# Two normalisations moved to GpSimd and done in place, with re-made instruction lists

**Profile.** How to read it: one execution, slowest core, us unless ns; L and a number is a source line. 1 busy time by engine, 2 the same in 40 slices (tenths; PEclk the granted TensorE clock), 3 DMA queues, 4 the chain that set the end, 5 groups by cost and what they waited for, 6 DMA issues and landing times.

```text
span 909.5 us, 21089 instructions
## 1 busy us (share of the span) xinstructions
PE 842.7 (93%) x7856; PEld 611.8 (67%) x7856; DVE 732.2 (81%) x1724; ACT 688.2 (76%) x1433; POOL 346.1 (38%) x813
## 2 busy tenths in 40 slices
PE   7998899999999999999998999999999999997872
PEld 6776666787567875686766876677766765675541
DVE  4766799878987889878887789888898899877971
ACT  3867787689877888778895788877887798787443
POOL 3000120077304561144630466116720385377276
PEclk9999999999999999999999999999999999999995
DMA  8010034202441123501145011530124124310441
GB/s 246 25 35 12 25 106 139 61 3 71 128 135 43 37 70 111 148 11 49 48 139 141 24 36 38 165 92 26 59 83 115 50 80 120 111 43 25 132 115 35
DMA packets 101220, 71.18 MB, mean 78 GB/s; under 512 B 9216, under 2 KB 100224, under 8 KB 101120
## 3 DMA queue, kind: packets, MB, share of 16 engines
q1 hardware_dynamic: 99392, 68.80, 25.9%
q10 hardware_dynamic: 1728, 1.05, 0.4%
HBM read 44.38 MB, written 25.17 MB: 76 GB/s over the span
## 4 chain that ended last, share of the span: by engine, by line
PE 73%; DVE 10%; POOL 4%; DMA 4%; SPq 3%; ACT 3%; issue 2%; ACTq 0%; DVEq 0%; POOLq 0%
PE ps L759 9%; PE ps L761 8%; PE ps L760 8%; PE ps L765 5%; PE ps L764 5%; PE ps L763 5%; PE ps L734 3%; PE ps L736 3%; PE ps L820 3%; PE ps L823 3%; PE ps L732 2%; PE ps L847 2%; PE ps L844 2%; PE ps L738 2%; DVE x L1077 2%; SPq L608 2%
## 5 line engine op out<-in xcount | busy, mean ns | idle before, releaser
L905 ACT ACTIVATE ps<-ps,bias_half 128x256 f32<-128x256 f32 (+2 forms) x448 | 237.6, 536 | 97.0 <-PE ps L765 76.4
L682 POOL TENSOR_TENSOR prob_lo<-prob_t 128x512 f16<-128x512 f32 x128 | 131.9, 1042 | 282.6 <-ACT prob_t L941 282.3
L759 PE MATMUL ps<-state_hi,w_hi 128*128 128x256 f16 (+2 forms) x528 | 162.8, 308 | 18.0 <-DVE run_lo L1046 10.4
L761 PE MATMUL ps<-state_lo,w_hi 128*128 128x256 f16 (+2 forms) x528 | 161.9, 307 | 0.0
L760 PE MATMUL ps<-state_hi,w_lo 128*128 128x256 f16 (+2 forms) x528 | 161.7, 306 | 0.0
L905 ACT ACTIVATE gate_g<-ps,bias 128x512 f32<-128x512 f32 (+2 forms) x176 | 100.3, 570 | 33.0 <-PE ps L765 24.7
L1032 DVE SCALAR_TENSOR_TENSOR ps<-ps,tanh_c 128x512 f32<-128x512 f32 (+2 forms) x176 | 96.0, 546 | 26.8 <-ACT tanh_c L916 25.9
L765 PE MATMUL ps<-run_lo,w_hi 128*128 128x256 f16 (+2 forms) x384 | 116.3, 303 | 0.0
L764 PE MATMUL ps<-run_hi,w_lo 128*128 128x256 f16 (+2 forms) x384 | 116.2, 303 | 0.0
L763 PE MATMUL ps<-run_hi,w_hi 128*128 128x256 f16 (+2 forms) x384 | 116.1, 302 | 0.0
L1097 DVE TENSOR_REDUCE row_max<-ps 128x4 f32<-128x512 f32 x128 | 86.6, 684 | 16.9 <-PE ps L823 16.7
(11 more groups left out here) (109 smaller groups left out, 2242.4 us busy)
## 6 DMA issues: line engine op xcount, KB each, us to landing
x_res<-in_x SPq DMA_DIRECT2D x32, 256.0 KB, 3.3
key_stack<-kept_key_hi SPq DMA_DIRECT2D x64, 128.0 KB, 2.5
query_stack<-kept_query_hi SPq DMA_DIRECT2D x64, 128.0 KB, 2.7
out<-result SPq DMA_DIRECT2D x32, 256.0 KB, 2.4
x_in<-in_x_t SPq DMA_DIRECT2D x29, 256.0 KB, 3.0
kept_key_hi<-key_hi SPq DMA_DIRECT2D x32, 128.0 KB, 2.2
kept_key_lo<-key_lo SPq DMA_DIRECT2D x32, 128.0 KB, 2.3
key_stack<-kept_key_lo SPq DMA_DIRECT2D x32, 128.0 KB, 2.8
```

Source lines behind the costliest of these rows:

```text
L682: pool.tensor_tensor(prob_lo[:, b, :, :], prob_t[:, b, :, :], prob_hi[:, b, :, :], ALU.subtract).then_inc(S["prob_lo_done"], 1)
L759: pe.matmul(o, w_hi[:, 0, w, :], columns(src_hi, u), start=True, stop=False)
L761: mm = pe.matmul(o, w_hi[:, 0, w, :], columns(src_lo, u), start=False, stop=t == 0)
L905: act.activation(dst, gate_bank(g, u, i), ACT.Tanh, bias=bc[:, w:w + 1], scale=scale).then_inc(S["gate_act"], 1)
```

**Old kernel.**

| what | before |
| --- | --- |
| median of 3 runs | 914.45 us (912.9 to 916.24) |
| profiled execution's own time | 912.48 us |
| its span | 909.5 us |
| mean granted PE clock | 0.98 |
| PE busy | 842.7 us (93%) x7856 |
| DVE busy | 732.2 us (81%) x1724 |
| ACT busy | 688.2 us (76%) x1433 |
| GpSimd (POOL) busy | 346.1 us (38%) x813 |
| DVE first normalisation (L1077) | 43.5 us, 128 of 403 ns |
| ACT second normalisation (L951) | 52.6 us, 128 of 486 ns |
| GpSimd `prob_lo` (L682) | 131.9 us, 128 of 1042 ns |
| GpSimd inverse root, the power (L671) | 64.9 us, 64 of 1015 ns |
| DVE low halves from PSUM, 128x512 (L1086) | 685 ns each |
| chain that ended last, by engine | PE 73%, DVE 10%, POOL 4%, DMA 4%, SPq 3%, ACT 3% |

**Reference program.**

```python
def _layernorm(x, axis=-1, eps=1e-05):
    m = jnp.mean(x, axis=axis, keepdims=True)
    v = jnp.var(x, axis=axis, keepdims=True)
    return (x - m) / jnp.sqrt(v + eps)

def L0(x, adj, Wg0, bg0, Wg1, bg1, Wih, Whh, bih, bhh):
    h = relu(einsum('ts,bsh->bth', adj, x @ Wg0 + bg0))
    h = relu(einsum('ts,bsh->bth', adj, h @ Wg1 + bg1))
    for p in range(1, 5):              # windows of p steps: an LSTM, its last state
        nw = T // p                    # overwrites step p-1 of each window
        last = lstm_last(Wih[p-1], Whh[p-1], bih[p-1], bhh[p-1],
                         h[:, :nw*p, :].reshape(B*nw, p, H))
        h = h.at[:, arange(nw)*p + (p-1), :].set(last.reshape(B, nw, H))
    return h

def L1(h, W, adj):                     # 4 heads of 32, mask from adj
    q, k, v = split(h @ W)
    scores = einsum('bhid,bhjd->bhij', q, k) / sqrt(32) + where(adj == 0, -inf, 0)
    return merge(einsum('bhij,bhjd->bhid', softmax(scores), v))

# x: (128, 128, 128) f32, that is 128 batch items of 128 steps x 128 features
x = _layernorm(x + L0(x, adj, ...))
x = _layernorm(x + L1(x, W, adj))
```

**Change tried.** GpSimd gets both normalisations of groups 0 to 6, each as four `tensor_scalar` of 128x128 on `x1`, in place; in group 7 the first stays on DVE and the second on ACT, the inverse roots come from `bn_aggr` on DVE and fewer GpSimd steps, and half of the `prob_lo` items go to DVE. The residual sum y is written to `x1` in SBUF instead of back into its PSUM bank, so that the bank is free after y. `z` and `result` go: the second residual sum is written into `x1` too, and the store reads `x1`. `gate_g` and `tanh_c` have one buffer for each of the two chains instead of four, so the second unit of a chain waits for the first; `u0` and `u1` become one `u`. `h2` is laid out by quads, so that a unit's 512 columns are contiguous. The lists of all engines are re-made.

```diff
+EITHER = {"x1": (("x1_done_pool", "x"), ("x1_done_dve", "x")), "out": (("out_done_pool", "r"), ("out_done_act", "r")),
+          "prob_lo": (("prob_lo_pool", "e"), ("prob_lo_dve", "e")), "root1": (("rstd_done1", "b"), ("rstd_done1", "n"))}
+
+
+def done_by(what, g, *at):
+
+    for sem, letter in EITHER[what]:
+        if (g, letter, *at) in COUNT.get(sem, {}):
+            return sem, COUNT[sem][g, letter, *at]
...
     elif kind == "o":
-        sem, last = "x1_done", (g, "x", *at)
+        sem, last = "y_done", (g, "y", *at)
...
-        u0 = sb("u0", [P, 2, QB, D], F32)
+        u = sb("u", [P, 2, QB, D], F32)
         h1_t = sb("h1_t", [P, 2, QB, T], F32)
-        u1 = sb("u1", [P, 2, QB, D], F32)
-        h2_hi = sb("h2_hi", [P, CHAINS, T, CB], F16)
-        h2_lo = sb("h2_lo", [P, CHAINS, T, CB], F16)
...
+        h2_hi = sb("h2_hi", [P, NQ, T, QB], F16)
+        h2_lo = sb("h2_lo", [P, NQ, T, QB], F16)
...
-        gate_g = sb("gate_g", [P, NQ, W], F32)
+        gate_g = sb("gate_g", [P, STATES, CHAINS, W], F32)
...
-        tanh_c = sb("tanh_c", [P, NQ, W], F32)
+        tanh_c = sb("tanh_c", [P, STATES, CHAINS, W], F32)
...
-        z = sb("z", [P, 2 * QB, D], F32)
-        result = sb("result", [P, 2 * QB, D], F32)
...
+        def second(u):
+
+            return UNITS[u][0] == 1 and UNITS[u][3] > 0
...
             def store(g, q):
-                sp.wait_ge(S[OUT_DONE], after(OUT_DONE, g, "r", q))
-                sp.dma_start(out_quads[g, q], quad(result, q % 2)).then_inc(out_stored[q % 2], 16)
+                sem_name, count = done_by("out", g, q)
+                sp.wait_ge(S[sem_name], count)
+                sp.dma_start(out_quads[g, q], quad(x1[:, g % 2], q)).then_inc(out_stored[q], 16)
...
+            def root_of_moments(n):
+                def go(g, q):
+                    i, piece = int(n) - 1, "nN"[int(n) - 1]
+                    cut = slice(q * QB, (q + 1) * QB)
+                    pool.wait_ge(S["moments_done" + n], after("moments_done" + n, g, "oO"[i], q))
+                    pool.tensor_tensor(minus_mean[:, i, cut], moments[:, i, cut, 0], minus_one[:], ALU.mult)
+                    pool.tensor_scalar(var_own[:, i, cut], moments[:, i, cut, 1], 1.0, EPS, ALU.mult,
+                                       ALU.add).then_inc(S["eps_done" + n], 1)
+                    pool.wait_ge(S["eps_done" + n], after("eps_done" + n, g, piece, q))
+                    pool.tensor_tensor(rstd[:, i, cut], var_own[:, i, cut], minus_half[:],
+                                       ALU.pow).then_inc(S["rstd_done" + n], 1)
...
+            def normalise(n):
+                def go(g, q):
+                    i = int(n) - 1
+                    pool.wait_ge(S["rstd_done" + n], after("rstd_done" + n, g, "bB"[i], q))
+                    for b in range(QB):
+                        r = q * QB + b
+                        ins = pool.tensor_scalar(x1[:, g % 2, r, :], x1[:, g % 2, r, :], minus_mean[:, i, r:r + 1],
+                                                 rstd[:, i, r:r + 1], ALU.add, ALU.mult)
+                    ins.then_inc(S["x1_done_pool" if n == "1" else "out_done_pool"], 1)
                 return go
...
             def residual(g, q, m):
 
-                last = quad_before(g, q, 2)
-                if last and m == 0:
-                    pool.wait_ge(S[OUT_DONE], after(OUT_DONE, last[0], "r", last[1]))
                 pool.wait_ge(S["mix_evac"], after("mix_evac", g, "m", q, m))
-                pool.tensor_tensor(z[:, (q % 2) * QB + 2 * m:(q % 2) * QB + 2 * m + 2, :],
-                                   mixed[:, m, :, :].rearrange("p (b h) d -> p b (h d)", b=2),
-                                   x1[:, g % 2, q * QB + 2 * m:q * QB + 2 * m + 2, :], ALU.add).then_inc(S["z_done"], 1)
-
-            run("POOL", {"b": inverse_root("1"), "B": inverse_root("2"), "e": prob_low, "m": residual})
+                pair = x1[:, g % 2, q * QB + 2 * m:q * QB + 2 * m + 2, :]
+                pool.tensor_tensor(pair, mixed[:, m, :, :].rearrange("p (b h) d -> p b (h d)", b=2), pair,
+                                   ALU.add).then_inc(S["z_done"], 1)
...
+            run("POOL", {"b": inverse_root("1"), "B": inverse_root("2"), "n": root_of_moments("1"),
+                         "N": root_of_moments("2"), "x": normalise("1"), "r": normalise("2"), "e": prob_low,
+                         "m": residual})
...
-                src_hi, src_lo = (h2_hi, h2_lo) if p == 1 else (state_hi, state_lo)
+                in_hi, in_lo = ((h2_hi[:, u, :, :], h2_lo[:, u, :, :]) if p == 1
+                                else (columns(state_hi, g, u), columns(state_lo, g, u)))
...
-                pe.wait_ge(S["prob_lo_done"], after("prob_lo_done", g, "e", q, 2 * m + 1))
+                for b in range(2 * m, 2 * m + 2):
+                    sem_name, count = done_by("prob_lo", g, q, b)
+                    pe.wait_ge(S[sem_name], count)
...
-                if i == G_ and shared_slot(g, u):
-                    act.wait_ge(S["input_done"], after("input_done", g - 1, "a", LAST[c]))
+                if i == G_ and second(u):
+                    act.wait_ge(S["input_done"], after("input_done", g, "a", u - 1))
...
-                dst = gate_g[:, slot(u), 0:n] if i == G_ else gate_bank(g, u, i)
+                dst = own(gate_g, g, u) if i == G_ else gate_bank(g, u, i)
...
             def cell_tanh(g, u):
 
-                n, c = size(u), chain(u)
-                if shared_slot(g, u):
-                    act.wait_ge(S["hidden_done"], after("hidden_done", g - 1, "u", LAST[c]))
+                if second(u):
+                    act.wait_ge(S["hidden_done"], after("hidden_done", g, "u", u - 1))
                 name, piece = ("input_done", "a") if UNITS[u][1] == 0 else ("cell_done", "d")
                 act.wait_ge(S[name], after(name, g, piece, u))
-                src = gate_bank(g, u, I_) if UNITS[u][0] == 1 else cell[:, c, 0:n]
-                act.activation(tanh_c[:, slot(u), 0:n], src, ACT.Tanh, scale=0.5).then_inc(S["tanh_done"], 1)
+                src = gate_bank(g, u, I_) if UNITS[u][0] == 1 else own(cell, g, u)
+                act.activation(own(tanh_c, g, u), src, ACT.Tanh, scale=0.5).then_inc(S["tanh_done"], 1)
...
-                act.wait_ge(S["offset_done2"], after("offset_done2", g, "B", q))
+                act.wait_ge(S["offset_done2"], after("offset_done2", g, "N", q))
...
-                    ins = act.activation(result[:, at, :], z[:, at, :], ACT.Identity, bias=offset[:, r:r + 1],
+                    r = q * QB + b
+                    ins = act.activation(x1[:, g % 2, r, :], x1[:, g % 2, r, :], ACT.Identity, bias=offset[:, r:r + 1],
                                          scale=rstd[:, 1, r:r + 1])
-                ins.then_inc(S["out_done"], 1)
+                ins.then_inc(S["out_done_act"], 1)
...
-                dve.tensor_tensor((u0 if k == 0 else u1)[:, q % 2, :, :],
+                dve.tensor_tensor(u[:, q % 2, :, :],
...
                 dve.wait_ge(S["turned_mm"], after("turned_mm", g, "o", q))
-                y = bank(g, "o", q).rearrange("p (b d) -> p b d", b=QB)
-                dve.scalar_tensor_tensor(out=y, in0=y, scalar=0.5, in1=quad(x_res, q), op0=ALU.mult,
+                if g > 1:
+                    dve.wait_ge(out_stored[q], 16 * (g - 1))
+                dve.scalar_tensor_tensor(out=quad(x1[:, g % 2], q), in0=bank(g, "o", q).rearrange("p (b d) -> p b d", b=QB),
+                                         scalar=0.5, in1=quad(x_res, q), op0=ALU.mult,
...
 
             def moments_of(n):
                 def go(g, q):
                     i = int(n) - 1
-                    src, at = ((bank(g, "o", q).rearrange("p (b d) -> p b d", b=QB), 0) if n == "1" else (z, q % 2))
                     if n == "1":
                         dve.wait_ge(S["y_done"], after("y_done", g, "y", q))
                     else:
                         dve.wait_ge(S["z_done"], after("z_done", g, "m", q, 1))
                     for b in range(QB):
-                        ins = dve.bn_stats(stats[:, i, q * QB + b, :], src[:, at * QB + b, :])
+                        ins = dve.bn_stats(stats[:, i, q * QB + b, :], x1[:, g % 2, q * QB + b, :])
...
                 return go
 
+            def aggregate(n):
+                def go(g, q):
+                    i = int(n) - 1
+                    dve.wait_ge(S["stats_done" + n], after("stats_done" + n, g, "bB"[i], q))
+                    for b in range(QB):
+                        ins = dve.bn_aggr(moments[:, i, q * QB + b, :], stats[:, i, q * QB + b, :])
+                    ins.then_inc(S["moments_done" + n], 1)
+                return go
+
             def normalise(g, q):
 
-                if g > 1:
-                    dve.wait_ge(S["z_done"], after("z_done", g - 2, "m", q, 1))
-                dve.wait_ge(S["rstd_done1"], after("rstd_done1", g, "b", q))
+                sem_name, count = done_by("root1", g, q)
```

(128 more changed lines are left out.)

494 lines of the change are left out of this document (231 added, 263 removed).

**Effect.** The kernel now needs 2.9% less time.

The changed kernel takes 888.1 us (median of 4 runs, 885.86 to 888.96), the one before 913.67 us on the same chip: a ratio of 0.9714, 95% interval 0.9685 to 0.9742, 2.9% faster. The forecast was 905.5 us.

A forecast was written before the change was run, and what follows sets the result against it. The prediction took PE to bound the kernel, busy 105.62 of 110 us in the steady stretch. Its terms, 5 + 2 + 4 - 2 = 9 us off 914.5, gave 905.5 us, range 896 to 916.

The forecast's parts named there:

- the two moved normalisations: Some 38 us off DVE and 46 off ACT; PE's direct waits on the first, 4.0 and 2.7 us, shrink: perhaps 5 us gained.
- the `h2` layout: In the matmuls on h2: contiguous columns bring 288 of them from 389 to 379 ns, 2.9 us at most, counted as 2.
- the last group: At the end, PE waits up to 7.8 us for prob_lo; half those items on DVE and shorter inverse roots give some 4 us.
- Work taken off DVE and ACT pays only where PE waits for it: Steady stretch: PE is the bound, so few of the some 38 and 46 us moved lie on its path.
- The costs: Waits for the shared gate_g and tanh_c, the single u and longer normalisation latency: about 2 us lost.
- the case for a slower kernel: GpSimd pieces cost 1 us, not 0.37; PE stalls two or three us in each of seven groups: about 925 us; slower 0.13.

**Why the prediction was wrong.**

It had the direction right and the size wrong: 9 us of gain were forecast and 25.6 measured (913.67 to 888.1 us).

**The step that failed: the new lists had no term in the sum.** The prediction priced the two moved normalisations, the `h2` layout and the last group, and put the re-made lists of the engines at nothing; it named PE's list only as something that GpSimd's latency might upset. The main cause of the larger gain is that the lists were re-made. With the old lists, the moved and in-place normalisations took 921.52 us, 0.7% more than before, and even with the normalisations of groups 0 to 6 left out altogether the time only fell to 904.06 us, 0.9% less. With the new lists and both normalisations back on DVE and ACT the kernel took 895.28 us, 2.2% less than before (1.7 to 2.7), where the whole change is worth 2.9%.

The other parts do not fill the gap. The early release of the PSUM bank was in all of these runs, in those with the old lists too; by itself it was not tried. The `h2` layout is worth some 2.4 us of busy time (its 288 matmuls took 111.6 us, then 109.2). Sharing buffers only adds waits. Behind the last gate matmuls PE's idle time fell by 1.5 us. Taken off at their full size, the 8.7 us of the kernel without those normalisations, 2.4 and 1.5 us leave some 13 of the 25.6 us that came only with the new lists.

How they work is seen only in part. Among PE's items those of the attention stand 5 to 21 places earlier on average, by kind, and the gates 12 later. Between the last gate matmuls of the first and of the last group PE was idle for 24.8 us before and 9.9 us after. With the new lists and both normalisations back on DVE and ACT it was idle for 18.2 us in the profiled execution, in which the gate matmuls' wait for the PSUM bank, 4.0 us before, was gone too. With only the second normalisation back, in single pieces, it was 9.4 us. With the old lists and both left out it stayed at 17.9 us. So the new lists and a freed DVE pay together.

PE's busy time in that stretch fell too, by 8.8 us in nearly as many matmuls. With the old lists it did not fall (706.15 us with the normalisations left out, 706.17 before). The `h2` layout is the smaller part of it, and since the profile models the ends of matmuls, waits shorter than such an end can be in the rest. That was not separated, nor was which exchanges in the lists matter, nor the order from the PSUM banks: PE's list also names the bank of each item, and 1068 of 1264 items have another one.

**"Work taken off DVE and ACT pays only where PE waits for it", read from the waits by name.** Nothing here speaks against the principle; the reading was too narrow. The sum took only waits that named the first normalisation, 4.0 and 2.7 us, and expected 5 us of them; 1.6 of the 2.7 us lay in the last group, where DVE keeps this work. The 4.0 us, gate matmuls that waited for the bank, did go; the 2.7 us, before the transposition, became 9.3 (3.3 for GpSimd, and 6.0 for DVE in the last group). In the interleaved stretch the waits that fell have other names as well: those for `run_lo`, a low half that DVE makes for the recurrence, and those for the transfers that fill the stacks of queries and keys. Before:

```profile
PE ps L759 <- DVE run_lo L1046: 5.9, 4, 3.2
PE ps L759 <- DVE x L1077: 4.0, 6, 1.2
PE ps L820 <- DMA key_stack<-kept_key_lo: 3.4, 2, 2.4
PE ps L820 <- DMA query_stack<-kept_query_lo: 2.3, 2, 1.7
```

and in the changed kernel:

```profile
PE ps L797 <- DVE run_lo L1079: 1.7, 4, 0.7
...
PE ps L859 <- DMA key_stack<-kept_key_hi: 1.1, 2, 0.9
PE ps L859 <- DMA key_stack<-kept_key_lo: 0.6, 1, 0.6
...
PE ps L859 <- DMA query_stack<-kept_query_lo: 0.2, 1, 0.2
```

Each is a wait for an item of an in-order list.

**Which of the moves pays.** With the new lists, the first normalisation off DVE is worth 0.5 to 0.7%, some 5 to 6.5 us: with it back on DVE alone the ratio to the kernel before was 0.9767 after 0.9714, and where the second was on ACT in both kernels 0.9777 after 0.9706. The second off ACT is worth nothing by its load: on ACT in single pieces, each in an idle gap where one was near, the kernel took 886.12 us, with GpSimd rid of the same pieces. Put there as a block of four at its inverse root, it took 899.96 us, and PE's wait for `run_lo` rose from 6.6 to 15.2 us. Moving it to GpSimd was one way to get it out of the recurrence's way, and a later place was another. The Trainium skill bears on this: the page "PSUM — Partial Sum Buffer", section "Engine vs sequencer instructions", calls the queues of ScalarE, VectorE and GpSimdE strict FIFO. The traces agree: the same 112 pieces of some 480 to 490 ns cost 13 us or nothing, by their place.

**The last group** was forecast to give 4 us, by half of the `prob_lo` items on DVE and shorter inverse roots. The wait that this went by, 7.8 us for `prob_lo`, is that of the whole run; 6.8 us of it lay in the last group. PE's waits behind the last gate matmuls were these before, among others:

```profile
PE ps L862 <- POOL prob_lo L682: 6.8, 3, 4.1
...
PE ps L784 <- DVE x L1077: 1.6, 1, 1.6
```

and in the changed kernel:

```profile
PE ps L823 <- DVE x L1118: 6.0, 3, 3.4
PE ps L903 <- issue: 3.3, 2, 2.8
PE ps L903 <- DVE prob_lo L1125: 2.7, 2, 2.1
```

The wait for `prob_lo` fell to 3.6 us on both engines, but in front of the same mixing matmuls (L903) another 3.3 us have no cause that the profile names, and the wait for the first normalisation rose to 6.0 us. The stretch took 62.80 us before and 64.70 after, with 30 matmuls more in it; PE's idle time in it fell by 1.5 us, to 26.7. So the 4 us came in small part at most. Undoing the last group's part alone was not tried.

**The `h2` layout** was forecast at 2 us; its 389 ns matmuls take 379 ns now, 2.4 us in all, as expected. The page "SBUF — State Buffer" of the Trainium skill, in "Door 1: The DMA port swizzle", tells of 16-byte lines that give full bandwidth from two hits on. The old layout put four 2-byte columns, 8 bytes, next to each other, which by that rule costs nothing; the trace has 10 ns in 389 for it, and the measurement decides.

**The costs** were put at 2 us, for the shared `gate_g` and `tanh_c`, the single `u` and the longer way of the normalisation. In PE's waits they came to some 3 us: in the interleaved stretch the transposition waits 3.3 us for GpSimd, where it waited 1.0 us for DVE, and the wait for `u` is 3.1 us after 1.8 (2.1 us in other kernels with the same single `u`). No wait of PE is named after the shared `gate_g` and `tanh_c`. A GpSimd piece of 128x128 took 454 ns where 365 was estimated, and was far from the 1 us of the case for a slower kernel. That case still came true in another form: with the old lists, the first normalisation moved behind each inverse root and the second likewise, PE waited 15.9 us for `prob_lo`, which stands behind them in GpSimd's list, and the kernel took 935.54 us.

**What to carry to other kernels.**

Where engines run fixed lists in order, price re-made lists as a part of the change of their own: read all of the bottleneck's idle time in the stretch, not only the waits that name what is moved. Before work is moved to an idle engine, try it in smaller pieces at a later place of the engine where it is; here blocks of four pieces in front of a critical item cost 13 us over the run and the same pieces apart nothing. And moving work without re-making the other engines' lists can lose: here 0.7 to 2.3%.

**What the runs showed of the hardware.**

On such pieces GpSimd took a third longer than DVE in the same run: the normalisation of 128x128 in SBUF 454 ns against 343, `prob_lo` of 128x512 1049 ns against 788. The larger cost of GpSimd here lay in what stood behind the pieces in its list.

The mean granted PE clock was 0.966 and 0.969 in the two kernels that moved the work within the old lists, 0.98 before and 0.985 in the changed kernel; PE was idle for 81.8, 69.2, 66.8 and 50.3 us in them. In the first two PE was also busy longer for the same 7856 matmuls, 852.3 and 850.9 us after 842.7, so a part of their loss lies in longer matmuls and not in waits. Total idle time alone does not order the clocks: a kernel with the new lists, whose second normalisation and stores came late, had 0.976 with 60.2 us idle. In the kernel before and the changed one the low clock lies in the end, with 0.76 and 0.82 behind the last gate matmuls and 1.00 in the interleaved stretch.
